# A four-layer decoder on eight cores: norm scaling moved behind products in five places, one head's keys joined early, and a new order of all queues

## Chip, cores and metric

One Trainium2 chip, all 8 cores, one program on each. A core holds 2 of the 16 sequences of the batch, and nothing passes between cores. The metric is device time in microseconds of the slowest core.

## What is computed

Twelve pre-norm sub-layers on `x` of 16 x 128 x 128 in float32, four layers (0 to 3) with three sub-layers each, all of the form `x = x + f(layernorm(x))`:

```python
def _layernorm(x, axis=-1, eps=1e-05):
    m = jnp.mean(x, axis=axis, keepdims=True)
    v = jnp.var(x, axis=axis, keepdims=True)
    return (x - m) / jnp.sqrt(v + eps)
```

In order: 0a rotary attention (16 heads of 8, causal); 0b a decaying sum over the context times the normed `x`; 0c an MLP whose two matrices are nine butterfly stages each; 1a a spectral filter (its strength comes from the first 1024 numbers of the normed `x` of batch 0) and a 24-bit code; 1b masked attention over the context; 1c a mixture of 8 linear experts, 2 chosen; 2a attention with relative positions; 2b attention over the context with relu on queries, keys and values; 2c attention plus 8 linear experts; 3a attention with unit rows and the kernel `(1 + arccos(q.k)) ** -3.2`, normalised by rows and columns; 3b attention over the context with one head of 128; 3c a mixture of 8 MLPs of width 512, 2 chosen, all computed.

## The kernel before

**Lanes.** Each core runs three lanes: A and B, one sequence each (`u` = 0, 1), and H (`u` = 2), 8 tokens of batch 0 that give the strength of 1a's filter and end after layer 0. Each engine has a class of stages (`TensorStages`, `VectorStages`, `ScalarStages`, `PoolStages`) whose methods are generators: one `yield` ends one step. Lanes and side jobs are interleaved by `ORDER` (L67), a string of digits per engine, one digit for one step of lane 0, 1 or 2 or of a side job. An engine takes its steps strictly in that order, so a step that waits holds all behind it. In TensorE's string 8 and 9 are fillers, a 128x512 bf16 product that nobody reads (L1962, L1969).

**Side jobs** run in layer 0 and shortly after: the butterfly stages are multiplied together (`up_stages`, `down_stages` on TensorE, L1933; `block_matrices` on VectorE and GpSimd, L1684 to L1697; `cross_products`, L1716, L2058), biases are split and turned (`bias_transpose`, L1989, after four small GpSimd steps), H gives the filter strength (`fractal`, ends in `circ`, L2134), and `lift_weights` (L2021) multiplies 9 pieces of 512 weight columns by a matrix that takes out the first row (needed for a constant column in `xn`).

**A normalisation** is `norm_stats`: batch statistics (L925), aggregate (L926), GpSimd's power of -0.5 (L1624), `xn = (x - mean) * rs` (L932), then TensorE's transpose (L410) and ScalarE's copy to `xnT` (L1328). Only then do the products of the sub-layer begin.

**A 16-head attention**: scores into the four banks `core` (L499, with a position product L489 before it in 2a), then per half a maximum (L1019) and the shift (L996; ScalarE's L1380 for group 1), transposes back into the banks (L508), exponentials (L1369), values (L528), output copy (L1374), transpose (L551), reciprocal and norm (L1009, L1010), addition to `x`. Both lanes share the four banks, so one lane's scores begin when the other's last exponential is done.

**3a**: project the rows (L716), squares (L1434), head norms (L1128 to L1146), transpose, cosines (L520), clip (L1153), two logarithms per half (L1463, L1465), their difference (L1159), tanh and arctan (L1473, L1478), logarithm and exponential (L1486, L1491), column sums per group of four heads (L1171 to L1174), values (L528). Tanh and arctan need another function table than logarithm and exponential (L120 is a table load). ScalarE's steps there are four per lane: `cosine_logs` twice, `angles`, `kernel_values`. **3b** comes after it: keys and values of the context (L688, L435), norm, queries (L693), scores (L699), maximum (L1195), exponential (L1507). **3c** is 64 products per lane into (L670) and 64 out of (L682) the hidden layers, in runs of four products (eight instructions).

Of the kernel before, what the change touches and what calls it, by code (L numbers as in the profile page):

```python
# [1 line left out]

# [15 lines left out]
HEADS = 16  # L18
# [50 lines left out]
        "024610636733270377177776170420211500110101010100110011010011",  # L69
    "sync":  # L70
        "00001112101",
    "tensor":
        "88888888888888880820021800802012000010000043343303a310411012121111212101121357012912071201701607"
        "169917017967010101909190997107010000011990011001110000910101011110119001019001991190101100000000"
        "919199999111111100100099900900000001101119091190191101991110109000000199910910190109110111199990"
        "010000001001000911009911911111101111910999199919999999999919199999999909909909090009099999901010"
        "919010199991901010010910010010100001010001101011111110111111111",
    "vector":
        "001212021002822822800008018881880704440101112120202020420201241202532111511121166106060606666611"
        "660666166666161001000010011111100000111001100001010000000000110100100001001111011111111111011011"  # L80
        "100111100000000000111110000011111100000101100101000001000101110100001000110000000011111010110010"
        "001011111011111100111010110101111111111000000000000110000000011111111110011000101110001010100000"
        "1011101110101111011011010101110111111",
    "scalar":
        "021000002060336333360121111211310522015051004415514051011505051010000011011101010101010000010111"
        "111100000000101110110100010101101100011001000001011101111010110101011010110101000001101000101101"
        "000101011111110111",
# [48 lines left out]
def decoder_program(nc, dram, cols, out):  # L136

    with ExitStack() as whole:
# [161 lines left out]
        ctx_sq = lane_sb("ctx_sq", [SEQ, DIM])  # L300

# [5 lines left out]
        squares = [t[:, 512:768] for t in pT]  # L307
        hidden = [t[:, 1024:1536] for t in pT]
# [12 lines left out]
        def settle(seen, u):  # L321

            per_layer = [(x_done, 1), (retained, 1), (var_ready, 3), (rstd_ready, 3), (xn_ready, 3),
# [69 lines left out]
        class TensorStages:  # L393
# [189 lines left out]
            def decay(self, u, n):  # L583
# [5 lines left out]
                self.seen.next(xn_ready[u])  # L589
# [96 lines left out]
            def single_keys_values(self, u):  # L686
                self.take_bank(KEYS_BANK, v_ready[u])
                nc.tensor.matmul(keys_bank[:, 0:128], field("L3_xattn_WkT"), ctxT[u][:, :], start=True, stop=True)  # L688
                self.values(u, "L3_xattn", ctxT, keys_bank[:, 128:256]).then_inc(kv_psum[u], 1)

            def single_queries(self, u):
                self.normed(u)
                nc.tensor.matmul(own[u][:, 0:128], field("L3_xattn_WqT"), xnT[u][:, :], start=True, stop=True)\  # L693
                    .then_inc(qk_psum[u], 1)

            def single_scores(self, u):
                self.wait(q_ready[u])
                self.seen.next(k_ready[u])
                nc.tensor.matmul(own[u][:, 0:128], plane(qk[u], 0), plane(qk[u], 2), start=True, stop=True)\  # L699
# [7 lines left out]
            def single_values(self, u):  # L707
                self.wait(attT_ready[u])
                nc.tensor.matmul(own[u][:, 0:128], attT[u][:, :], tok[u][:, 0:128], start=True, stop=True)\
                    .then_inc(y_psum[u], 1)  # L710

            def project_rows(self, u):

                self.pe.wait_ge(lifted_in, 16)
# [1719 lines left out]
```

## Time and profile before

| | |
|---|---|
| median of 3 runs | 276.97 us (276.96 to 277.82) |
| the profiled execution | 276.09 us |
| span of its slowest core (7) | 274.3 us |
| spans of all cores | 266.0 to 274.3 us |
| busy, core 7 | TensorE 225.2, VectorE 156.6, ScalarE 124.3, GpSimd 46.4 us |
| chain that ended last | TensorE 45%, VectorE 31%, ScalarE 12%, DMA 6% |

A busy TensorE here includes the fillers: 35.9 us (98 late ones) and 7.0 us (19 early ones). The chain that ended last is followed back from the last instruction, so its rows show for each moment what the end of the kernel hung on.

### The profile page before, as it was taken

Reading aid. Unit: us, or ns where it says so; the run is one execution under the profiler, and the core shown is the slowest. Engines: PE = TensorE matmul, PEld = TensorE weight load, DVE = VectorE, ACT = ScalarE, POOL = GpSimd, SP = SyncE. Lnnn points to the kernel's source line nnn. Section 1 sums busy time; section 2 is a strip of 40 time slices with the busy share of each in tenths; the row PEclk is TensorE's granted clock in tenths of the full one; section 3 lists DMA queues with packets and bytes.
Section 4 is the critical chain, followed back from the end, with each engine's and each line's share of the span. In section 5 each row is a group of like instructions: output and inputs, shape, how many; then the busy total and the mean of one; then the engine's idle time right before and its main releaser. Section 6 shows DMA issues by size and latency. Waiting matters only on the chain.

```text
span 274.3 us, 4374 instructions; the slowest of 8 cores (266.0 to 274.3 us)
## 1 busy us (share of the span) xinstructions
PE 225.2 (82%) x1641; PEld 143.0 (52%) x1641; DVE 156.6 (57%) x475; ACT 124.3 (45%) x288; POOL 46.4 (17%) x97
## 2 busy tenths in 40 slices
PE   8778869897987789899888878778585939899996
PEld 2446735663444546453544564436131315589996
DVE  2489497574476476422476666765953936525222
ACT  1105543587244313320635455235299997353331
POOL 5496704132000010300120120020000000000000
PEclk9977999999999878678999979968976886999999
DMA  5999950000000000594700000000000000000000
GB/s 118 298 346 321 333 204 0 4 0 0 0 2 0 4 0 0 223 243 171 132 2 0 4 0 0 4 0 0 2 0 0 0 1 0 2 0 2 0 12 10
DMA packets 7270, 16.73 MB, mean 61 GB/s; under 512 B 449, under 2 KB 5585, under 8 KB 6865
## 3 DMA queue, kind: packets, MB, share of 16 engines
q1 hardware_dynamic: 7250, 16.46, 19.7%
q8 instruction: 13, 0.21, 0.3%
q14 instruction: 7, 0.06, 0.1%
HBM read 13.18 MB, written 3.28 MB: 60 GB/s over the span
## 4 chain that ended last, share of the span: by engine, by line
PE 45%; DVE 31%; ACT 12%; DMA 6%; issue 3%; POOL 1%; SPq 1%; DVEq 0%; ACTq 0%
DVE hs L1019 7%; PE own L670 5%; PE core L682 5%; DVE pT L996 5%; PE core L499 5%; PE core L508 3%; PE core L489 3%; DMA first<-in_first 3%; DMA sx<-shift 2%; ACT L120 2%; DVE x_all L1101 2%; PE aside L1969 2%; DVE hs L1171 2%; ACT sx L1369 2%; DMA shift<-sx 2%
## 5 line engine op out<-in xcount | busy, mean ns | idle before, releaser
L1624 POOL TENSOR_TENSOR rs<-mv,minus_half 128x1 f32<-128x1 f32 (+1 forms) x27 | 15.0, 554 | 157.3 <-DVE mv L926 157.2
L1969 PE MATMUL aside<-warm 128*128 128x512 bf16 x98 | 35.9, 459 | 0.0
L1019 DVE TENSOR_REDUCE hs<-core 128x8 f32<-128x1024 f32 x20 | 24.3, 1217 | 14.9 <-PE core L499 14.9
L508 PE MATMUL core<-first,pT 128*128 128x128 f32 x160 | 26.3, 302 | 7.1 <-DVE pT L996 5.9
L1369 ACT ACTIVATE sx<-core 128x512 f32<-128x512 f32 x40 | 23.5, 600 | 10.7 <-PE core L508 10.5
L508 PEld LDWEIGHTS core<-first,pT 128*128 128x128 f32 x160 | 19.8, 154 | 13.5 <-DVE pT L996 11.4
L528 PE MATMUL own<-sx,v 128*32 128x128 f32 x384 | 20.2, 286 | 1.2 <-DVE v L1174 0.8
L996 DVE TENSOR_TENSOR pT<-core,hs 128x512 f32<-128x512 f32 x30 | 19.9, 684 | 0.5
L1328 ACT COPY xnT<-own 128x128 f32<-128x128 f32 (+1 forms) x24 | 6.2, 258 | 29.0 <-PE own L410 28.8
L1969 PEld LDWEIGHTS aside<-warm 128*128 128x128 bf16 x98 | 10.7, 117 | 15.8 <-issue 13.9
L1101 DVE SCALAR_TENSOR_TENSOR x_all<-core,gate,x_all 128x128 f32<-128x128 f32 x32 | 11.2, 349 | 13.2 <-PE core L682 12.8
L528 PEld LDWEIGHTS own<-sx,v 128*32 128x32 f32 x384 | 13.9, 113 | 8.8 <-issue 3.9
L410 PE MATMUL own<-first,xn 128*128 128x128 f32 (+1 forms) x24 | 7.8, 324 | 12.1 <-DVE xn L932 10.5
L1630 POOL TENSOR_TENSOR kX<-qk,first 128x512 f32<-128x512 f32 x10 | 10.4, 1039 | 40.6 <-ACT qk L1340 36.4
L670 PE MATMUL own<-xnT,later 128*128 128x128 f32 x128 | 16.8, 277 | 0.0
L932 DVE TENSOR_SCALAR xn<-x_all,mv,rs 128x128 f32<-128x128 f32 (+2 forms) x27 | 10.0, 369 | 11.7 <-POOL rs L1624 11.4
L1380 ACT ACTIVATE pT<-core,hs 128x128 f32<-128x128 f32 x40 | 11.5, 374 | 9.0 <-DVE hs L1019 9.0
L670 PEld LDWEIGHTS own<-xnT,later 128*128 128x128 f32 x128 | 15.4, 192 | 0.3
L499 PE MATMUL core<-kX,qk 32*128 32x512 f32 x80 | 13.2, 733 | 2.7 <-ACT sx L1369 1.6
L410 PEld LDWEIGHTS own<-first,xn 128*128 128x128 f32 (+1 forms) x24 | 3.6, 148 | 21.3 <-DVE xn L932 10.8
L120 ACT ACT_TABLE_LOAD x9 | 11.5, 1283 | 0.9 <-PEq L2421 0.7
L1009 DVE RECIPROCAL hs<-own 128x16 f32<-128x16 f32 (+1 forms) x11 | 2.7, 248 | 12.6 <-PE own L551 12.6
(300 smaller groups left out, 436.7 us busy)
## 6 DMA issues: line engine op xcount, KB each, us to landing
later<-in_later SPq DMA_DIRECT2D x1, 2404.5 KB, 20.1
later<-in_later SPq DMA_DIRECT2D x1, 2244.0 KB, 25.9
later<-in_later SPq DMA_DIRECT2D x1, 2048.0 KB, 31.7
sx<-shift SPq DMA_DIRECT2D x8, 256.0 KB, 5.0
shift<-sx SPq DMA_DIRECT2D x2, 768.0 KB, 4.6
shift<-pT SPq DMA_DIRECT2D x2, 768.0 KB, 3.7
blocks<-in_blocks SPq DMA_DIRECT2D x2, 576.0 KB, 10.4
stages<-in_stages SPq DMA_DIRECT2D x2, 512.0 KB, 12.0
```

Source lines behind the costliest of these rows:

```text
L120: self.act.preload_act_table_set(name)
L499: nc.tensor.matmul(by_head(bank(g)[0:n, 0:PER_GROUP * n], PER_GROUP), qk[u][rows, 0:n], masked_keys(u)[rows], start=first, stop=True).then ...
L508: last = nc.tensor.transpose(out, rows, ident)
L528: last = nc.tensor.matmul(own[u][rows:rows + 32, t * 128:t * 128 + n], v32[u][0:n, pair, 2 * b:2 * b + 2, :], sx[u][0:n, h * 128:h * 128 + ...
L670: last = nc.tensor.matmul(plane(out, c), field("L3_ffn_W1")[:, a:a + 128], xnT[u][:, :], start=True, stop=True)
L682: last = nc.tensor.matmul(pair_bank(u, e % 2)[:, 0:128], plane(hidden_of(u, e), e % FOUR * 4 + c), field("L3_ffn_W2")[:, a:a + 128], start ...
L996: nc.vector.tensor_tensor(group_heads(summed[u], g, SEQ), by_head(bank(g), PER_GROUP), per_head(minus_m, SEQ), ALU.add).then_inc(shift_rea ...
L1019: nc.vector.tensor_reduce(hs[u][:, heads], by_head(core[:, half * HALF:half * HALF + HALF], HEADS // 2), AX, ALU.max, negate=True).then_in ...
L1101: return nc.vector.scalar_tensor_tensor(out=self.x[u], in0=y, scalar=gate[u][:, e:e + 1], in1=self.x[u], op0=ALU.mult, op1=ALU.add)
L1369: nc.scalar.activation(sx[u][:, g * 512:g * 512 + 512], place, ACT.Exp, scale=HSCALE)\
L1624: nc.gpsimd.tensor_tensor(rs[u][0:n, 1:2], mv[u][0:n, 1:2], minus_half[0:n, :], ALU.pow).then_inc(rstd_ready[u], 1)
L1969: nc.tensor.matmul(aside[:, :], warm[:, 0:128], warm[:, :], start=True, stop=True)
```

## The change

**1. Norm scaling in the products' results.** In 1c, 2b, 3a and 3b the raw `x` is transposed (`x_transpose`) and multiplied by weights whose columns have been centred on the chip; the factor `rs` is applied to the product. In 0b the mean is subtracted in the product with the decayed sum, and `rs` comes in the addition.

```diff
+            def x_transpose(self, u, done=None):
+
+                self.seen.next(var_ready[u])
+                if done is None:
+                    self.wait(xn_ready[u])
+                else:
+                    self.pe.wait_ge(done, self.seen.count[done.num])
+                nc.tensor.transpose(own[u][:, :128], x_all[:, batch_columns(u)], ident).then_inc(xnT_psum[u], 1)
```

`xn_ready` now counts the last addition to `x` there. VectorE runs `stats_alone` (L925, L926) without L932. In 1c the gate logits become a `scalar_tensor_tensor` with `rs`, and one step `scale_gates` multiplies the gates by `rs`. In 2b each half has one more small step, and each shift becomes a `scalar_tensor_tensor`:

```diff
+                    if raw:
+                        yield from self.after(last)
+                        if half == 0:
+                            self.wait(rstd_ready[u])
+                        last = nc.vector.tensor_scalar(hs[u][:, heads], hs[u][:, heads], rs[u][:, 1:2], None, ALU.mult)
```

In 3a one VectorE step `unit_bias` writes the 384 projected columns, times `rs` plus bias, to SBUF, and ScalarE's squares read it from there; the rescaling after the norms has five small steps instead of six.

**2. More to lift.** `lift_weights` has 14 pieces instead of 9: three of 512 columns, one of 8 and one of 128 are centred first, then 9 as before. Seven run in layers 0 and 1, four at the start of 2c, three in 3a. `later` grows by 639 columns (0.33 MB). The `lifted_in` wait moves from 3a to 3c.

**3. 3b's keys joined early.** Keys, values, and the products of keys with the query weights and bias are made in 2a (`single_keys_values`, `single_products`); in 3b the queries product and its copy fall away:

```diff
             def single_attention(self, u):
-                yield self.single_keys_values(u)
-                yield self.norm_transpose(u)
-                yield self.single_queries(u)
-                self.wait(v_ready[u])
+                yield self.x_transpose(u)
                 yield self.single_scores(u)
```

**4. ScalarE's 3a by single operations.** `cosine_logs`, `angles` and `kernel_values` yield after every instruction: 14 steps per lane instead of 4.

```diff
                 for half in range(2):
+                    tables.use(TANH_ARCTAN)
                     self.wait(logs_diff[u])
                     steps.append(self.marked(nc.scalar.activation(self.halves(sx[u])[half], self.halves(pT[u])[half],
                                                                   ACT.Tanh, scale=0.25)))
+                    yield
```

**5. Column sums by halves**: two rounds of three instructions over 1024 columns instead of four rounds of four over 512.

**6. New `ORDER` strings** for all five queues. The fillers go from 19 and 98 to 30 and 73. Read out, with lane and sub-layer:

- TensorE, layer 0: before, B's scores come after A's whole attention and nearly all up and down stages; after, they come ahead of all of them, and the stages follow.
- TensorE, 2a: before, A's values, then B's position products and B's scores; after, B's position products stand between A's transposes, and B's scores ahead of A's values. B's keys for 3b (`SKV`) stand between A's last position product and A's scores. 2b and 2c alternate in the same way.
- TensorE, end of 3a: before, `A 3b.KV, A 3b.norm, B values 0, A 3b.q, B values 1, A 3b.scores, B values 2, A 3b.T, B values 3, A 3b.values, B output, A 3c.norm, A 3c.router, A 3c.hidden 0`; after, `A 3b.x, A 3b.scores, A 3b.T, A 3b.values, A 3c.norm, B values 0 and 1, A 3c.router, B values 2 and 3, A 3c.hidden 0`.
- ScalarE, 3a: before, `A logs 0, B norm, A logs 1, B squares, B norms, A angles, B rows, A kernel, B logs 0, B logs 1, A output, B angles, A attT, B kernel, A 3b (5 steps)`; after, `A tanh 0, tanh 1, arctan 0, B rows, A arctan 1, ln 0, ln 1, exp 0, exp 1, B log, A exp 2, exp 3, B log x3, A output, B tanh 0, A attT, B tanh 1, B arctan 0, A 3b.norm, B arctan 1, A 3b.exp, B ln 0, A 3b.attT, B ln 1, B exp 0 to 3`. The function table changes four times in both.

## Rows read from the trace of the kernel before

**Rows 1.** Spans and mean granted TensorE clock of two of the cores.
```profile
core 6: 266.0 us, clock 0.949
core 7: 274.3 us, clock 0.907
```
**Rows 2.** Chain that ended last, core 7, layer 0: start us, us, what.
```profile
44.83 0.61 DVE w_up L2058
...
53.23 0.27 DVE x_all L1037
```
**Rows 3.** Timeline, VectorE and GpSimd, layer 0: start us, us, engine, line, operation.
```profile
21.72 1.70 DVE L1691 TENSOR_TENSOR blocks<-block_mine_up,block_others_up 128x128 f32<-128x128 f32 x1
25.18 0.29 DVE L1691 TENSOR_TENSOR blocks<-block_mine_up,block_others_up 128x128 f32<-128x128 f32 x1
37.27 1.23 DVE L1019 TENSOR_REDUCE hs<-core 128x8 f32<-128x1024 f32 x1 [0.31 <-PE core L499]
...
21.59 1.26 POOL L1800 TENSOR_TENSOR wide_in<-down_mine,down_others 128x512 f32<-128x512 f32 x1
```
**Rows 4.** The same chain, filter and first masked attention.
```profile
65.75 0.86 PE core L2021 x2
...
76.37 1.15 PE core L499 x8
```
**Rows 5.** The same chain, A's normalisation ahead of 1c and its first experts.
```profile
90.82 0.31 DVE stats L925
...
91.42 0.56 POOL rs L1624
...
92.01 0.36 DVE xn L932
...
94.54 1.73 PE core L656 x2
```
**Rows 6.** VectorE's timeline: the statistics behind A's last expert of 1c.
```profile
101.99 0.29 DVE L925 BATCH_NORM_STATS2 stats<-x_all 128x6 f32<-128x128 f32 x1
```
**Rows 7.** The same chain, 2a to 2c: position products, then four of the scores.
```profile
121.55 3.47 PE core L489 x4
...
127.89 1.19 PE core L499 x8
...
139.38 1.19 PE core L499 x8
...
146.47 1.19 PE core L499 x8
...
179.96 2.09 PE core L499 x8
```
**Rows 8.** Groups of instructions by line and shape: busy us, mean ns | idle before.
```profile
L1019 DVE TENSOR_REDUCE hs<-core 128x8 f32<-128x1024 f32 x20 | 24.3, 1217 | 14.9 <-PE core L499 14.9
L996 DVE TENSOR_TENSOR pT<-core,hs 128x512 f32<-128x512 f32 x30 | 19.9, 684 | 0.5
```
**Rows 9.** ScalarE's timeline, 3a and 3b.
```profile
187.51 0.38 ACT L1434 ACTIVATE pT<-own 128x256 f32<-128x256 f32 x1
...
197.20 1.15 ACT L1463 ACTIVATE pT<-sx,first 128x1024 f32<-128x1024 f32 x1 [3.48 <-DVE sx L1153]
...
228.55 2.18 ACT L1491 ACTIVATE sx<-sx 128x512 f32<-128x512 f32 x4
...
233.62 0.37 ACT L1507 ACTIVATE sx<-own,hs 128x128 f32<-128x128 f32 x1 [1.38 <-DVE hs L1196]
```
**Rows 10.** The same chain, start of 3c.
```profile
239.35 1.85 PE own L670 x16
...
244.41 0.89 PE core L682 x8
```
**Rows 11.** Stretches: us, busy of PE, PEld, DVE, ACT, POOL, granted clock, DMA, GB/s.
```profile
204.00:231.00 27.00, 17.21 (x87) 7.58 (x87) 15.57 (x44) 26.35 (x33) 0.55 (x1) 0.75 0.00 0
...
239.30:274.30 35.00, 32.08 (x275) 30.93 (x274) 10.49 (x50) 12.43 (x28) 1.10 (x2) 1.00 0.02 5
```

More of the change, by code:

```diff
@@ L1 @@
 from contextlib import ExitStack
+from functools import partial
 import numpy as np
@@ L300, in decoder_program @@
         ctx_sq = lane_sb("ctx_sq", [SEQ, DIM])
+        single_v, single_m, single_row = ([sb(f"single_{n}{u}", [SEQ, DIM]) for u in OWN_RANGE] for n in ("v", "m", "row"))
         oT = [t[:, 0:256] for t in sx]
@@ L933, in norm_stats, with stats_alone, added @@
                     .then_inc(xn_ready[u], 1)
+                self.seen.next(xn_ready[u])
                 yield
+            def stats_alone(self, u, n=SEQ):
+                yield from self.after(nc.vector.bn_stats(stats[u][0:n, 0:6], self.x[u]))
+                nc.vector.bn_aggr(mv[u][0:n, :], stats[u][0:n, :]).then_inc(var_ready[u], 1)
+                yield
+            def added(self, u, ins):
+                ins.then_inc(xn_ready[u], 1)
+                yield
+                self.wait(xn_ready[u])
             def later_weights(self):
@@ L1122, in add_hidden_expert, with unit_bias @@
                 return self.add_expert(u, pair_bank(u, e % 2)[:, 0:128], e)
+            def unit_bias(self, u):
+                self.wait(proj_psum[u])
+                self.wait(rstd_ready[u])
+                nc.vector.scalar_tensor_tensor(out=qkv_rows[u], in0=own[u][:, 0:384], scalar=rs[u][:, 1:2],
+                                               in1=field("L3_attn_qkv_rows"), op0=ALU.mult, op1=ALU.add).then_inc(max_ready[u], 1)
+                yield
+                self.wait(max_ready[u])
             def unit_rows(self, u):
@@ L1193, in single_max @@
                 self.wait(scores_psum[u])
-                m = hs[u][:, 2:3]
-                yield from self.after(nc.vector.tensor_reduce(m, own[u][:, 0:128], AX, ALU.max, negate=True))
-                nc.vector.tensor_scalar(m, m, DIM ** -0.5, None, ALU.mult).then_inc(scores_taken[u], 1)
+                self.wait(rstd_ready[u])
+                scaled = pT[u][:, 0:128]
+                yield from self.after(nc.vector.scalar_tensor_tensor(out=scaled, in0=own[u][:, 0:128], scalar=rs[u][:, 1:2],
+                                                                     in1=single_row[u][:, :], op0=ALU.mult, op1=ALU.add))
+                nc.vector.tensor_reduce(hs[u][:, 2:3], scaled, AX, ALU.max, negate=True).then_inc(scores_taken[u], 1)
                 yield
@@ L1280, in geodesic_attention @@
             def geodesic_attention(self, u):
-                yield from self.norm_stats(u, one=True)
+                yield from self.stats_alone(u)
+                yield from self.unit_bias(u)
                 yield from self.unit_rows(u)
@@ L1432, in unit_squares @@
             def unit_squares(self, u):
-                self.wait(proj_psum[u])
-                nc.scalar.activation(squares[u], own[u][:, 0:256], ACT.Square).then_inc(h_ready[u], 1)
-                nc.scalar.copy(value_slots(u)[:, :, :, 0:HDIM], in_pairs(own[u][:, 256:384]))
+                self.wait(max_ready[u])
+                nc.scalar.activation(squares[u], qkv_rows[u][:, 0:256], ACT.Square).then_inc(h_ready[u], 1)
+                nc.scalar.copy(value_slots(u)[:, :, :, 0:HDIM], in_pairs(qkv_rows[u][:, 256:384]))
             def unit_norms(self, u):
@@ L1553, in relu_attention @@
                 yield self.take_queries(u, ACT.Relu)
-                yield from self.attention(u)
+                yield from self.attention(u, rs[u][:, 1:2])
             def mixture_and_attention(self, u):
@@ L1743, in decoder_program @@
             pieces = [(at, min(512, n_lifted - at)) for at in range(0, n_lifted, 512)]
+            centred_at, turned_at = (cols["later"][name][0] for name in ("L3_attn_w_qkvT", "L3_xattn_WqT"))
+            centred = [(at, min(512, turned_at - at)) for at in range(centred_at, turned_at, 512)] + [(turned_at, DIM)]
             @block.gpsimd
@@ L2181, in lift_copies @@
                 def lift_copies():
-                    for i, (at, n) in enumerate(pieces):
+                    for i, (at, n) in enumerate(centred + pieces):
                         act.wait_ge(lift_psum, i + 1)
```

273 lines of the change are left out of this document (156 added, 117 removed).

## The prediction

> **What bounds the kernel now.** I read the spans first: cores that do the same work differ by 8.3 us, and the longest has the lowest granted clock [rows 1]. So the time is that of an unlucky core, and TensorE's clock is a cost of its own. Then the chain that ended last, from end to start. From 239.35 on it is TensorE alone: products in runs of eight instructions, 0.89 us a run, TensorE's clock at full speed (2.4 GHz) and busy for 32.08 of 35.00 us [rows 10, 11]. The change touches none of these runs. What it can move is the time at which A's 3c starts, 239.35. Ahead of that, from 204 to 231, ScalarE is busy for 26.35 of 27.00 us with both lanes' 3a [rows 11]. From the last exponential of B's kernel (228.55 + 2.18 = 230.7 [rows 9]) to 239.35 are another 8.6 us: they hold A's 3b, whose exponential stands at 233.62 [rows 9], B's column sums and A's last norm. So A, long finished with 3a, waits for ScalarE to finish B. From 128 to 180 the bound is a ring through the shared banks: one lane's scores to the other's take 146.47 - 139.38 = 7.09 us [rows 7], of which VectorE has two maxima of 1.22 and three shifts of 0.68, 4.5 us [rows 8]. Where no other lane covers it, a norm lies whole on the chain: statistics 0.31, aggregate 0.20, power 0.56, `xn` 0.36 and the gaps, 90.82 to 92.37, 1.55 us [rows 5]. Layer 0 is a mix of all queues; the mark there is lane H's end at 53.23 + 0.27 = 53.5 [rows 2], which starts the filter strength.
>
> **The change part by part.** I follow the new order of all queues, each instruction with its duration of before, and compare five marks.
>
> *Layer 0, -4.7 us.* B's first maximum is at 37.27 [rows 3]; in the new order B's scores need A's exponentials and B's spread keys only, and the maximum starts at about 26.8. That isn't yet a gain for H. GpSimd now stands idle until B's keys (23.0), and behind them it still has some 10.4 us of block, cross and bias steps (the additions 1.26 each [rows 3]), so the last bias part is ready at about 34.2, and TensorE waits for it in front of five up products. These end with their copies at about 38.9. VectorE then has the four crossing steps in one piece, 4.3 us with B's output between, and ends them at 43.7; before it ended at 44.83 + 0.61 = 45.4 [rows 2]. From there before took 8.1 us to H's end, because H's normed rows came late; after, H's rows are ready at 44.6, and turn, copy, hidden product, gelu, output and addition take some 5.1. H ends at 48.8 instead of 53.5. 0b without `xn` gives 0.36 per lane, part of this. The larger load of `later` costs nothing: the first lift stands at about 39, and before the same piece had landed by 30. That holds if no queue adds a wait; at worst the layer gives nothing.
>
> Here a row bears on the estimate: the same 128x128 addition of two SBUF tensors took 1.70 us at 21.72, beside a GpSimd addition of 1.26 us that had begun just before, and 0.29 alone [rows 3]. The Trainium skill (SBUF — State Buffer, Who interferes with whom) says that a VectorE instruction with two SBUF inputs and a GpSimd one that reads SBUF block each other, whoever starts first. The trace agrees. By that rule a further collision on H's path costs 1.4 us, and the layer gives -3.3 with one; the sum goes without it.
>
> *Filter and first attention, -1.4 us.* The strength's chain is the same, but two of its TensorE steps stood behind lift pieces; that gives 0.6. Two lifts of 0.86 and one of 0.66 lay on the chain between 65.75 and 76.37 [rows 4]; one stays, under a norm. Against it the position table's two steps (0.65 each) now stand among 1a's on VectorE. Net 0.8.
>
> *1c, -2.9 us.* A's `x` is transposed at once after its addition. The products no longer wait for statistics, power and `xn`, but the logits still wait for statistics and power (1.2 of the 1.55 us). What goes is `xn` 0.36, and transpose, copy and router, about 1.2, which now run beside statistics and power; the logits also move ahead of B's norm step. That is 2.3 at the logits. `scale_gates` adds 0.25 (bounds from this trace 0.15 to 0.35, its small steps). With B's additions put between A's experts the statistics of 101.99 [rows 6] come 2.5 earlier in this step, and A's position products 2.9, as B's experts no longer stand in front of A's projections at half clock (the pair at 94.54 took 1.73 [rows 5]).
>
> *2a, +0.8 us.* The wait for the DMA ahead of 121.55 keeps its length; keys, values and products of 3b lie under it, except B's keys and values, 0.65 us at full clock and 1.3 at half, which stand in front of A's scores. I take 0.8: the four position instructions there took 3.47 us, so the clock is about to rise [rows 7].
>
> *A's 2a scores to A's first logarithm of 3a, -3.0 us.* Before: 127.89 to 197.20, 69.3 us [rows 7, 9]. New order, from A's scores as 0: B's position products are done under A's transposes, B's scores at 9.0 instead of 11.5; A's 2b scores at 17.0 (18.6), B's at 25.8 (28.2). In 2b the norm is off the path, but VectorE, the ring's bound, gets back two small steps of about 0.2 per lane and loses `xn` 0.36: no gain from its sum. The three shifts become a form with two operations. At 128 columns such a form takes 0.35 against 0.29; at 512 this trace shows none, so I bound the extra by 0 and 0.24 each and take 0.06. Four lifts then stand in 2c: A's scores at 39.5 (37.3), later than before, but B's at 46.4 (52.1), because B is no longer held by A's experts. From then on both lanes' experts share VectorE, A's `x` is done at 56.7 (51.4), and 3a needs only 9.6 us from there to the first logarithm instead of 17.9: the squares no longer wait behind B's exponentials (A's stood until 187.51 [rows 9]), `x` is transposed at once, one rescaling step is gone. `unit_bias` adds about 0.6 (0.42 to 0.75, between 256 and 512 columns), and a lift of 0.86 stands in front of the projection. First logarithm at 66.3.
>
> *3a's end, -3.2 us.* ScalarE's work stays: about 13.1 us per lane, four table loads of 1.28. Its stretch from A's first logarithm to B's last exponential was 33.4; I get 35.4, because A's norm copy, exponential and copy of 3b now stand between B's arctan and exponentials. But A's 3b is then over before B's kernel is, and from B's last exponential to A's first 3c product there are 3.6 us (half a column sum's round, B's four value steps) instead of 8.6. One step is bad: `A 3c.xn` stands behind B's first column sum, about 1.2 us. It is in the sum. Halves instead of groups save two rounds' small steps (about 0.5 each) per lane, but the first value product waits 1.2 longer: nothing.
>
> *3c, 0.* TensorE bound as now; B's 3b fits between A's hidden products with less than 0.5 us of stall.
>
> Sum: -4.7 - 1.4 - 2.9 + 0.8 - 3.0 - 3.2 = -14.4. A walk leaves out what no row names. The ring shows how much: scores 1.19, two maxima 2.43 and three shifts 2.05 [rows 7, 8], with the last transposes and the last exponential (about 1.0), make 6.7 of 7.09. My walk has part of these gaps, so over the 111 us from 127.9 to 239 I take 3.3 us back, and 0.7 for layers 0 and 1: -10.4. Profiled execution 276.09 - 10.4 = 265.7; the median of the runs is 0.9 above that execution, so **266.6 us**.
>
> **Rivals.**
> *The whole sum comes* (no step takes anything back): 276.97 - 14.4 = 262.6. For it: each mark was followed through all queues. Against: the ring's 0.4 us.
> *Layer 0 gives nothing*: GpSimd's 10 us behind B's keys hold TensorE longer than I find, and the filter strength starts as before. 266.6 + 4.7 = 271.3. Against: the last up copy may come 1.7 us later before that happens.
> *A's 3b doesn't come ahead* (the change doesn't do what it says): one of its ScalarE steps is not ready at its place, holds B's arctans or exponentials, and the 3.2 come back. 269.7. Against: A's column sums by halves end 0.8 us before ScalarE reaches A's output copy in my walk; that is thin.
> *Norms were hidden, queues cancel out*: 276 to 277.8.
> *Slower: 3c starts at half clock.* Fillers fall by 25, and while ScalarE works on 3a TensorE is granted 0.75 on average [rows 11], that is 1.2 GHz part of the time, after stretches in which it stood idle. At 1.2 GHz the eight instructions of a score group took 2.09 us against 1.19 [rows 7], so a 3c run would take some 0.8 more. With 10.4 us saved, this decides from 13 of 32 runs on; at 16 runs the time is 266.6 + 12.8 = 279.4. Against: six fillers and B's values still stand in front of the first run, and the clock was full from 239.30 on.
>
> **How the numbers follow.** Forecast 0.33, whole sum 0.22, layer 0 nothing 0.20, 3b not ahead 0.11, cancel out 0.05, slower 0.09. About 0.3% is what a measurement of this kernel can tell from no change. Faster 0.86, same 0.05, slower 0.09. The range reaches from below the whole sum (shift and collision bounds, 2 us) to above layer 0's failure (2 us): 260.5 to 273.
>
> **What would show it.** H's last addition at 49 to 50; B's first maximum near 27; A's 2a scores near 120; 3c's first run near 229 on core 7, some 3.6 us behind B's last exponential, A's 3b exponential between B's arctan and logarithm; 3c still some 35 us to the end. Wrong if a new wait stands in front of 3b on ScalarE, if TensorE waits for GpSimd in layer 0 past 36, or if the clock row falls in 3c.

## The result, and the profile after

The changed kernel takes 265.72 us (median of 4 runs, 265.18 to 266.89) against 277.39 us for the kernel before beside it: ratio 0.958, 95% interval 0.954 to 0.963. Forecast was 266.6. Measured again beside the last experiment (`x_anchor`), the same kernel took 266.91 us, ratio 0.966 (0.960 to 0.973). Its profiled execution took 266.89 us, its slowest core is now core 0. In some executions, whatever the kernel, the cores of one die show a lower clock and the time is longer: the ratios leave these out, the medians in us do not. I call a norm *folded* where its scaling has moved behind the product, and *unfolded* where `xn` is made first.

The spans of the changed kernel's slowest and fastest core; they answer to [rows 1]:

```profile
core 0: 265.0 us, clock 0.916
core 1: 258.8 us, clock 0.921
```

VectorE's timeline in the changed kernel, core 0, layer 0, where [rows 2, 3] had B's maximum at 37.27 and H's addition at 53.23:

```profile
26.75 1.23 DVE L1052 TENSOR_REDUCE hs<-core 128x8 f32<-128x1024 f32 x1 [0.75 <-PE core L511]
...
42.72 0.70 DVE L2136 TENSOR_TENSOR w_up<-up_mine,up_others 128x516 f32<-128x516 f32 x1
...
48.27 0.28 DVE L1078 TENSOR_TENSOR x_all<-x_all,own 8x128 f32<-8x128 f32 x1 [0.90 <-PE own L430]
```

ScalarE's timeline there, end of 3a, where [rows 9] had A's exponential of 3b (now L1577) at 233.62, behind B's last exponentials (now L1560):

```profile
193.69 1.15 ACT L1524 ACTIVATE pT<-sx,first 128x1024 f32<-128x1024 f32 x1 [2.83 <-DVE sx L1215]
...
221.68 0.40 ACT L1577 ACTIVATE sx<-pT,hs 128x128 f32<-128x128 f32 x1
...
224.32 2.17 ACT L1560 ACTIVATE sx<-sx 128x512 f32<-128x512 f32 x4
```

B's maximum comes 10.5 us earlier, H ends 5.0 us earlier (core 0 against core 7 of before; 4.5 between the medians below), and A's 3b is done with ScalarE before B's last exponentials start. One stretch ran at a lower clock than before. These are stretches of the changed kernel (us, busy of PE, PEld, DVE, ACT, POOL, granted clock): the filter, the error correction of 1a, ScalarE's stretch in 3a, and 3c, which answers to [rows 11]:

```profile
48.60:60.10 11.50, 8.78 (x56) 6.21 (x54) 8.65 (x47) 8.22 (x21) 4.07 (x6) 1.00 0.00 0
60.10:73.00 12.90, 12.47 (x45) 5.96 (x47) 5.30 (x18) 2.47 (x8) 0.55 (x1) 0.60 0.00 1
193.70:226.50 32.80, 19.43 (x92) 7.82 (x92) 19.24 (x43) 32.61 (x45) 1.65 (x3) 0.79 0.00 1
...
229.70:265.00 35.30, 32.42 (x277) 31.18 (x277) 11.19 (x50) 11.98 (x27) 1.10 (x2) 1.00 0.02 5
```

From 60 to 73 the granted clock is 0.60: TensorE ran most of the time at 1.2 GHz. Before, that part ran at 2.4 GHz on every core.

To compare runs, I cut each profiled execution at eight marks and take the median of the eight cores: end of H's last addition; end of the copy that finishes the filter; A's first maximum in 1b; A's first maximum in 2a; A's first logarithm; end of B's last exponential; start of 3c's first hidden product; end of its last product. Medians of parts don't add up to the median of the whole.

| us | H ends | filter | to 1b | to 2a | to logarithm | ScalarE's stretch | to 3c | 3c |
|---|---|---|---|---|---|---|---|---|
| before | 52.9 | 12.6 | 11.4 | 52.0 | 64.3 | 33.3 | 8.5 | 32.6 |
| changed | 48.4 | 11.5 | 14.0 | 51.1 | 66.1 | 32.9 | 3.1 | 33.0 |
| `x_layer0` | 52.4 | 13.7 | 14.0 | 48.8 | 66.0 | 32.8 | 3.2 | 33.0 |
| `x_norm0b` | 51.2 | 11.5 | 12.2 | 48.8 | 66.0 | 32.8 | 3.2 | 32.9 |
| `b_order` | 51.1 | 14.7 | 11.4 | 52.5 | 65.1 | 37.3 | 4.1 | 36.6 |
| `x_norms12` | 47.8 | 11.5 | 14.0 | 52.9 | 74.6 | 32.8 | 3.3 | 33.6 |
| `x_keys_late` | 47.8 | 11.5 | 14.0 | 50.9 | 65.4 | 36.6 | 3.1 | 38.3 |
| `x_tail` | 48.3 | 11.5 | 14.0 | 51.4 | 65.7 | 32.1 | 12.8 | 32.7 |
| `x_mid_old` | 48.5 | 11.5 | 11.8 | 48.2 | 72.7 | 32.8 | 3.1 | 33.0 |
| `x_warm` | 48.8 | 11.5 | 11.7 | 48.9 | 66.6 | 32.8 | 3.2 | 33.0 |
| `x_lift_early` | 47.3 | 12.0 | 12.8 | 51.1 | 65.1 | 32.8 | 3.2 | 32.9 |
| `x_warm2` | 47.9 | 11.5 | 11.8 | 47.8 | 65.8 | 32.8 | 3.2 | 32.9 |
| `x_best` | 47.6 | 11.5 | 11.7 | 47.1 | 66.2 | 32.8 | 3.2 | 33.0 |
| `x_anchor` (changed, again) | 48.3 | 11.5 | 14.0 | 50.0 | 66.3 | 32.9 | 3.1 | 33.0 |

The gain stands at both ends: -4.5 and -1.1 up to the filter, -5.4 and -0.4 around the end of 3a. The middle gives back: +2.6 in 1a, +1.8 between 2a's first maximum and the first logarithm. So my first theory was that the order is all and the folded norms are worth nothing. The experiments reject it.

### The profile page after: what moved, and what is told of

Same layout as the page of the kernel before. It is cut to its first block, busy times and chain, and to the rows that moved or that the text cites. A ratio compares the mean times of both kernels' runs of the same rounds, so it can differ in the third digit from the quotient of the medians.

```text
span 265.0 us, 4370 instructions; the slowest of 8 cores (258.8 to 265.0 us)
## 1 busy us (share of the span) xinstructions
PE 220.0 (83%) x1641; PEld 139.2 (53%) x1641; DVE 154.3 (58%) x448; ACT 125.4 (47%) x295; POOL 46.8 (18%) x97
## 4 chain that ended last, share of the span: by engine, by line
PE 51%; DVE 24%; ACT 17%; DMA 3%; issue 3%; POOL 0%; SPq 0%; DVEq 0%; ACTq 0%; POOLq 0%
DVE hs L1052 6%; PE own L682 6%; PE core L694 5%; PE core L520 5%; PE core L501 4%; PE core L511 4%; PE aside L2034 3%; DMA sx<-shift 3%; PE core L2100 3%; DVE x_all L1155 3%; PE own L540 3%; DVE pT L1029 3%; ACT sx L1430 2%; ACT L121 2%; PE aside L2041 2%
## 5 line engine op out<-in xcount | busy, mean ns | idle before, releaser
L520 PE MATMUL core<-first,pT 128*128 128x128 f32 x160 | 24.6, 287 | 7.1 <-DVE pT L1029 5.8
L2041 PE MATMUL aside<-warm 128*128 128x512 bf16 x73 | 26.3, 452 | 0.0
L520 PEld LDWEIGHTS core<-first,pT 128*128 128x128 f32 x160 | 18.0, 145 | 12.9 <-DVE pT L1029 8.9
L540 PE MATMUL own<-sx,v 128*32 128x128 f32 x384 | 18.8, 280 | 2.1 <-DVE v L1233 2.1
L1029 DVE TENSOR_TENSOR pT<-core,hs 128x512 f32<-128x512 f32 x24 | 16.0, 683 | 0.3
L2041 PEld LDWEIGHTS aside<-warm 128*128 128x128 bf16 x73 | 8.3, 118 | 12.3 <-issue 10.5
L501 PE MATMUL core<-sx,first 128*128 128x512 f32 x16 | 11.4, 852 | 3.6 <-DMA sx<-shift 3.6
L1441 ACT ACTIVATE pT<-core,hs 128x128 f32<-128x128 f32 x32 | 9.1, 371 | 7.8 <-DVE hs L1052 7.8
L511 PE MATMUL core<-kX,qk 32*128 32x512 f32 x80 | 11.4, 638 | 1.1 <-ACT sx L1430 0.5
L121 ACT ACT_TABLE_LOAD x9 | 11.5, 1283 | 0.9 <-PEq L2501 0.7
L948 DVE TENSOR_SCALAR xn<-x_all,mv,rs 128x128 f32<-128x128 f32 (+2 forms) x16 | 7.6, 482 | 6.3 <-POOL rs L1694 6.3
L1435 ACT COPY sx<-own 128x256 f32<-128x256 f32 (+1 forms) x13 | 4.6, 357 | 13.4 <-PE own L540 13.3
## 6 DMA issues: line engine op xcount, KB each, us to landing
blocks<-in_blocks SPq DMA_DIRECT2D x2, 576.0 KB, 10.5
```

What stands on the lines that cost most here:

```text
L121: self.act.preload_act_table_set(name)
L501: nc.tensor.matmul(bank(g), ident, dshift[u][:, g * 512:g * 512 + 512], start=True, stop=False)
L511: nc.tensor.matmul(by_head(bank(g)[0:n, 0:PER_GROUP * n], PER_GROUP), qk[u][rows, 0:n], masked_keys(u)[rows], start=first, stop=True).then ...
L520: last = nc.tensor.transpose(out, rows, ident)
L540: last = nc.tensor.matmul(own[u][rows:rows + 32, t * 128:t * 128 + n], v32[u][0:n, pair, 2 * b:2 * b + 2, :], sx[u][0:n, h * 128:h * 128 + ...
L1029: nc.vector.tensor_tensor(group_heads(summed[u], g, SEQ), by_head(bank(g), PER_GROUP), per_head(minus_m, SEQ), ALU.add).then_inc(shift_rea ...
```

## The experiments

### The order and the norms, each without the other

`x_layer0`: layer 0's steps in the old order, everything else kept. The changed kernel's `ORDER` prefix up to `B 0c.out` is replaced, on each engine. With it the early fillers fall from 30 to 19, and the position table goes back to its early place:

```diff
 # TensorE, layer 0, by steps
-A scores, H scores, A values, B scores, B transposes, up and down stages between B's and H's values
+A scores, H scores, A values, up and down stages, B scores, B transposes
```

> The changed kernel with layer 0 in the relative order of the kernel before on all four engines, up to the last step of B's hidden products (19 instead of 30 warm-up products, blocks and masks as before, the position table early again); 0b keeps its folded norm, and what stands behind layer 0 keeps the new order. Order theory: H's last addition ends near 52.9 again instead of 48.5, total 269.5 to 271. Folding theory: the folded norm of 0b carries part of it; H's last addition then ends near 50 to 51 and the total is 267 to 268.

272.09 us, ratio 0.982 (0.975 to 0.988): 5 to 6 us lost, more than either theory said. H ends at 52.4 although 0b's norm is still folded, and the filter, with the table's steps in it, takes 13.7 instead of 11.5. The order is needed; what of the loss comes from the fillers and the table is not separated.

`x_norm0b`: the reverse, the new order with 0b's norm unfolded (the step that uses it is changed to match).

```diff
             def retention(self, u, n):
-                yield from self.stats_alone(u, n)
+                yield from self.norm_stats(u, False, n)
```

> The changed kernel with the norm of layer 0's retention computed on VectorE again, right behind its aggregate, in all three lanes (three operations more); nothing else is moved. In the run that had the new order without any folded norm H's last addition ended at 51.1 and the filter took 14.7, in the run with the old order and this norm folded 52.4 and 13.7; the changed kernel has 48.4 and 11.5. Joint theory: this one norm carries most of what the new order of layer 0 gives, since its operation waits for GpSimd behind blocks and masks there; H's last addition ends at 50.5 to 51.5, total 268 to 269. Order theory: three operations of 0.3 us and two waits for GpSimd: H ends at 49 to 49.7, total 266.3 to 267.

268.83 us, ratio 0.971 (0.966 to 0.977), as the joint theory had it: 3.1 us above the changed kernel's first result and 1.9 above its second, whose interval it overlaps. H ends at 51.2, 2.8 later in the median. That median hides two cases. On four cores (0, 1, 6, 7) B's maximum to H's end takes 24.0 to 24.1 us; in the changed kernel it takes 21.8 to 22.2 on all eight. So three instructions of nominally 0.3 us cost some 2.1 us. On the other four it takes 25.4 to 26.3: there the granted clock also fell to 1.2 GHz, at 47.2 to 47.6 us. Part of the loss comes back in 1a (12.2 instead of 14.0), where the clock was low for less time on seven of the eight cores. VectorE's timeline on core 1 shows the first case:

```profile
31.63 0.20 DVE L943 BATCH_NORM_AGGREGATE mv<-stats 128x2 f32<-128x9 f32 x1
32.70 1.28 DVE L949 TENSOR_SCALAR xn<-x_all,mv,rs 128x128 f32<-128x128 f32 x1 [0.87 <-POOL rs L1691]
```

VectorE waits 0.87 for GpSimd's power, then `xn` takes 1.28 instead of 0.36 [rows 5], and the next lane's norm waits again (0.65). In layer 0 the new order leaves little to cover these.

`b_order`: the kernel before with the new order of layer 0 and of the end of 3a only, ScalarE's single operations included. Two things could not be separated: the position table keeps its old, early place, and B's keys of 3b stand behind A's gate bias in 3c.

```diff
-                yield self.angles(u)
-                yield self.kernel_values(u)
+                yield from self.angles(u)
+                yield from self.kernel_values(u)
 # and ORDER: layer 0 and 3a/3b/3c as in the changed kernel
```

> The kernel before with nothing of the change but its order: layer 0 of all four engines as in the changed kernel, and in layer 3 ScalarE's geodesic work handed out by single operations, with A's single-head attention between B's operations and A's steps ahead of B's column sums. Norms, weights, keys, sums by quarters and the nine lifts stay those of the kernel before, and so does the order from layer 1 to 2c. Order theory: H's last addition near 48.5 (before 52.9), the distance from B's last exponential to 3c's first product near 3.1 (before 8.5), and layer 1's error correction stays at full clock since its lifts and fillers are there (11.4): total 277.5 - 4.5 - 5.4 = 267.6, down to 266 if the crossing's 1.0 comes too. Folding theory: without the folded norms, the early keys and the sums by halves the order gives only about half: 271 to 273.

280.42 us, ratio 1.016 (1.009 to 1.023): slower than before. Both expectations miss, mine by 13 us. The distance to 3c falls from 8.5 to 4.1, so the order does what it is for; but H ends at 51.1 (49.1 to 53.1 by core), the filter takes 14.7 with the table's steps in it, ScalarE's stretch grows by 4.0 and 3c by 4.0. The order alone is a loss in the form that could be built; the table's and the late keys' places have their part in it.

### The early keys

`x_keys_late`: the changed kernel with 3b's keys and products made late.

```diff
             def single_attention(self, u):
+                yield self.single_keys_values(u)
+                yield self.single_products(u)
                 yield self.x_transpose(u)
```

> The changed kernel with the keys and values of 3b and their products with the query weights made late again: A's behind its output product of 3a (ScalarE's four copies ahead of A's norm of 3b, between B's operations), B's behind A's gate bias of 3c. Order theory: A's four copies (about 1.2 us) stand in ScalarE's stretch and on A's chain into 3c, 2a is free of 2.4 us of such work: total +0 to +1.5, 265.7 to 267.2, the distance from B's last exponential to 3c's first product up from 3.1 to 4 to 5. Folding theory: the early keys are what lets A's attention slip between B's operations; without them the distance returns to 6 to 8.5 and the total to 269 to 271.

275.66 us is the median of six executions; the ratio, 0.988 (0.977 to 0.999), rests on two of them, 271.48 and 274.09 us. So some 5 to 8 us are lost, about what the folding theory said or somewhat more, and far from the order theory's 1.5 at most. ScalarE's timeline on core 0 shows one half of it, in the stretch where ScalarE is the bound:

```profile
215.89 0.37 ACT L1565 ACTIVATE qk<-own,later 128x128 f32<-128x128 f32 x1 [1.84 <-PE own L430]
216.16 0.26 ACT L1566 COPY single_v<-own 128x128 f32<-128x128 f32 x1
217.79 0.28 ACT L1570 ACTIVATE single_m<-own 128x128 f32<-128x128 f32 x1 [1.38 <-PE own L710]
217.96 0.27 ACT L1571 ACTIVATE single_row<-own 128x128 f32<-128x128 f32 x1
218.12 1.06 ACT L1537 ACTIVATE sx<-pT 128x1024 f32<-128x1024 f32 x1
```

Two waits for TensorE, 3.2 us, and four copies, with B's tanh queued behind: the stretch is 3.7 longer, and `b_order` has the same (its waits are 1.19 and 0.88 on core 3). The other half is in 3c, 38.3 instead of 33.0 in the median, where B's keys share a bank with A's gate bias. On cores 0 and 1, at full clock, it is 35.4; on the other six the granted clock fell for 3.4 to 10.2 us within 3c. `b_order` has its keys there too. So slipping A's 3b into B's kernel pays because no round trip to TensorE is left in it.

`x_tail`: the old order at the end of layer 3, norms and keys kept (VectorE's and TensorE's steps go back likewise).

```diff
 # ScalarE, end of 3a, by steps
-B tanh 1, B arctan 0, A 3b.norm, B arctan 1, A 3b.exp, B ln 0, A 3b.attT, B ln 1, B exp 0 to 3, A 3c.norm, B output
+B tanh 1, B arctan 0, B arctan 1, B ln 0, B ln 1, B exp 0 to 3, A 3b.norm, A 3b.exp, A 3b.attT, B output, B attT, A 3c.norm
```

> The changed kernel with the end of layer 3 in the order of the kernel before: A's norm, exponential and transposed copy of 3b behind B's last exponential on ScalarE, B's column sums and normalisation ahead of A's 3b and 3c steps on VectorE, B's value products ahead of A's on TensorE; norms stay in the products' results. Order theory: the distance from B's last exponential to the first hidden product of 3c goes back from 3.1 towards the 8.5 us of the kernel before, less what the removed query product and copy of 3b save (about 1): total 269 to 271. Folding theory: what shortened this distance is that 3b has no key, value and query step left, not the order; then the total stays within 1 us of 265.7.

274.39 us, ratio 0.989 (0.982 to 0.997). The distance is 12.8, above even the 8.5 of before. Part of that is my edit: thirteen late fillers stayed in A's chain, which is then the bound; two groups of them take 2.31 and 1.46 us. Without these it would be some 9, an estimate that leaves the clock as it was. The clock has its part too: TensorE's timeline on core 0 has it idle for 7.64 us, and its granted clock was 0.50 from 215.2 to 232.3.

```profile
224.01 1.10 PE L540 MATMUL own<-sx,v 128*32 128x128 f32 x16 [7.64 <-DVE v L1233]
```

So the order's sign is shown, its size is not.

### 1c and 2b

`x_norms12`: two of the five norms unfolded, 1c's and 2b's; the first lines are those of 2b.

```diff
             def relu_attention(self, u):
-                yield from self.stats_alone(u)
+                yield from self.norm_stats(u)
                 self.keys_elsewhere(u)
-                yield from self.attention(u, True)
+                yield from self.attention(u)
```

> The changed kernel with two of the five norms scaled as in the kernel before, those of 1c and of 2b: the norm's scaling and subtraction on VectorE ahead of the transpose, plain router, expert and shift operations (the scaling of the gates and the two scalings of the maxima are gone with it). Nothing else is moved. The prediction's sum had 2.9 for 1c and most of the 3.0 between A's scores of 2a and A's first logarithm for these: undoing them would then cost 3.5 to 5.9, total 269 to 271.5. Order theory: what a folded norm saves on VectorE it spends on waits for the products, so undoing it costs 0 to 1.5, total 265.7 to 267.2.

278.28 us, ratio 1.007 (1.003 to 1.012): the whole gain and more is gone, where I expected at most 5.9 us. 2 to 3 of it lie in 1c (to 2a 52.9 instead of 51.1, or 50.0 in `x_anchor`), within the spread of the cores there; 8.5 is 2b. TensorE's timeline, core 0, from B's values of 2a:

```profile
143.88 0.45 PE L413 MATMUL own<-first,xn 128*128 128x128 f32 x1 [4.26 <-DVE xn L948]
144.12 1.92 PE L520 MATMUL core<-first,pT 128*128 128x128 f32 x8
```

and the chain there:

```profile
142.09 0.56 POOL rs L1693
...
142.68 1.06 DVE xn L948
```

In the new order A's transpose stands on TensorE's queue ahead of B's transposes of 2a, which are long ready. Raw `x` holds them for 1.53 us in the changed kernel; normed `x` holds both lanes for 4.26 us, and behind that stall the eight transposes take 1.92 us instead of 1.04: the clock has fallen too (granted 0.67 from 139.24 to 146.04). It comes to 4.6 us up to A's maximum of 2b (22.5 instead of 17.9) and 4.1 up to that of 2c (26.3 instead of 22.2, both core 0), of which B's own norm has its part.

`x_mid_old`: is the folded norm also worth this in the old order? Base is `x_warm2` (below).

```diff
 # TensorE, 2b and 2c, by steps
-A 2b.scores, B 2a.values, A transposes 0 and 1, B 2b.x, B 2b.queries, B 2b.scores, A values, B transposes, B values, four lifts, A 2c
+A 2b.scores, B 2a.values, A transposes, A values, B 2b.x, B 2b.scores, A 2c.router, B transposes, two lifts, A 2c.scores, B values
```

> The run with 22 fillers, and on all four engines the steps from A's maxima of 2a to B's 2c back in the order of the kernel before (A's 2b and 2c ahead of B's), with the folded norms and early keys kept; of the four lifts that stood ahead of A's scores of 2c two stay there and two go ahead of B's. Folding theory, that a norm scaled in the products' results shortens A's chain in any order: with the old order the stretch from A's scores of 2a to A's first logarithm was 64.3 with norms on VectorE, so it comes to 60.5 to 62.5 here instead of 65.8, total 258 to 260. Joint theory, that folding and the new order serve only each other: the old order gains nothing from folded norms, 64 to 67 here, total 261 to 263.5.

266.66 us, ratio 0.963 (0.958 to 0.967), against 0.949 for its base, and above both expectations. The old order brought ten more late fillers with it (105 instead of 95). From 2a's maximum to the logarithm it takes 72.7 in the median and 71.4 where the clock stays full (core 3): 7.1 more than the 64.3 of the kernel before, with the same order, unfolded norms and no lifts there. From A's maximum of 2a to that of 2b it took 18.5 or 18.6 us on seven cores, and 18.6 on core 0 of the kernel before; to B's maximum of 2b it took 28.5 on core 3, and 28.3 before. So in the old order 2b's fold gains nothing there, which speaks against "a fold gains in any order". The loss lies behind: 3.4 up to A's maximum of 2c, 1.3 from there to B's, 2.2 from there to the logarithm. How it shares out between lifts, added fillers and B's steps stays open.

### TensorE's clock in 1a

`x_warm`: eight fillers in the error correction, four ahead of the filter's third product and four singly behind later products (the lines below show the first four).

```diff
 "tensor", each 9 a late filler, 6 the filter's third product, 5 the position table
- ...70161709 650101...
+ ...70161709 9999 650101...
```

> The changed kernel with eight more 128x512 products of ones in layer 1's error correction: four ahead of the third product of the fractal filter, where TensorE idles 1.75 us at 57.5 (core 0), and one behind each of B's latents, A's code product, B's checksums and A's code sum. Nothing else is moved. Clock theory: in the changed kernel TensorE was busy only 2.0 of the 4 us from 56 to 60, its granted clock was then 0.50 to 0.67 from 61 to 71, and the products of this part took 0.60 us instead of 0.38. With the gap filled the clock stays at 1.00, and from the end of the filter to A's first maximum of 1b it takes about 11.5 us instead of 14.0: total about 263.3 instead of 265.7 (ratio to the kernel before 0.950). Rival, the order theory: these 2.6 us come from the order of the lifts and the position table in this part, the low clock only goes with them; then the fillers stand in the way of the products and the time is 265.7 to 266.7.

263.94 us, ratio 0.953 (0.947 to 0.958). TensorE's timeline in the changed kernel, then the same stretch with the fillers (core 0 of both):

```profile
59.25 0.49 PE L2084 MATMUL core<-first,fractal_tile 128*128 128x128 f32 x2 [1.75 <-DVE fractal_tile L2208]
...
61.29 0.76 PE L623 MATMUL own<-xnT,circ 128*128 128x128 f32 x2
```
```profile
59.60:71.40 11.80, 10.75 (x54) 4.76 (x54) 5.75 (x21) 2.43 (x8) 1.10 (x2) 1.00 0.00 1
```

TensorE waited 1.75 us for the filter and was busy 1.99 of the 4 us from 56 to 60; then the clock fell. With the gap filled the clock stays at 1.00 and this part takes 11.7 instead of 14.0, on every core. The clock theory holds; the order theory (no gain) falls. The ratios alone wouldn't show it, as their intervals touch; this part does. Before, it took 11.4, so the fillers give back 2.3 of the 2.6. The Trainium skill (TensorE: Matmul & The Clock Gate, Part 1) says that a monitor gates the array's clock by how busy TensorE has lately been; the trace agrees: busy 1.99 of 4 us before the clock fell, 10.75 of 11.80 where it stayed full.

`x_lift_early` moves two lifts out of 2c, with five fillers more in the error correction and four late ones taken out: 265.23 us, ratio 0.955 (0.948 to 0.961), a little above both expectations.

```diff
 "tensor", each 7 a lift
- ...70161709 650101... and four 7 ahead of A's 2c
+ ...7016170979 65010101..., one 7 behind A's code sum, one ahead of A's 1b queries, two ahead of A's 2c
```

> The changed kernel with the lifts numbered 5 to 8 drawn forward into the filter and the error correction (the seventh ahead of the filter's third product, the eighth behind A's code sum, the ninth ahead of A's queries of 1b), with six fillers beside them (five at new places) and four late fillers taken out; 2c keeps two lifts instead of four. Clock theory: as for the run with fillers alone, the 2.6 us of the error correction come back; the two lifts that leave 2c (1.0 us of TensorE each, on the chain there) give another 0 to 2: total 261.5 to 263.5. Rival, that lifts in 2c cost nothing since VectorE's maxima wait for other things there: the same as with fillers alone, 263.3, or, if the lifts stand in the way in 1b, 264 to 265.

Two lifts out of 2c give 0.6 from 2a to the logarithm where the clock stays full (65.1 instead of 65.7), and against `x_warm` they cost 1.6 in the filter and 1a. No gain is left.

`x_warm2`: 14 more fillers in 1b to 2a.

```diff
-...10000091 901090... ...11111110 010001...
+...10000091 999 901090... ...11111110 999 010001..., eight more likewise
```

> The run with eight fillers in the error correction, and 14 more where TensorE still waits in 1b to 2a: three ahead of A's first transposed scores of 1b, two ahead of A's and one ahead of B's transposed output of 1b, one ahead of B's transpose and one ahead of its router of 1c, three ahead of B's transpose of 2a and three ahead of A's first skewed scores. Clock theory: in the run with eight fillers the granted clock still fell to 0.50 to 0.70 for 4 to 16 us between 92 and 124, at another place on each core, each time behind a stretch with TensorE busy under 3 of 4 us; from A's first maximum of 1b to that of 2a it took 46.8 to 50.0 us by core. With the gaps filled it takes 46 to 47 on every core: total 260.5 to 262. Rival: the waits there are for VectorE and for the skewing transfers, the low clock falls into slack; then 263.5 to 264.5.

262.08 us, ratio 0.949 (0.943 to 0.954). From 1b's maximum to 2a's it takes 45.7 on the best core, whose clock is now full throughout (the line below), but still 50.8 on another: two cores keep their clock there, six still lose it, most of them for a shorter time.

```profile
71.10:116.80 45.70, 40.77 (x343) 24.12 (x343) 26.32 (x77) 17.20 (x52) 4.25 (x6) 1.00 0.30 94
```

### A version that beats both

`x_best`: `x_warm2` with two of the lifts of 2c in 2a, in the places of five fillers. `x_anchor` is the changed kernel beside it, unedited.

```diff
 "tensor", 2a
- ...B selfproj 99, A SKV ... A SPROD 999, A skew 0...
+ ...B selfproj 7, A SKV ... A SPROD 7, A skew 0...
```

> The changed kernel itself, with no edit, beside the next run: every theory expects the ratio of the first result again, 0.958 (0.954 to 0.963), with 14.0 us and a granted clock near 0.60 in layer 1's error correction.

> The run with 22 fillers, with two of the four lifts that stand ahead of A's scores of 2c drawn forward into 2a in place of five fillers: one ahead of the product of A's single keys, one ahead of A's first skewed scores, where TensorE waits 0.7 us and more for the skewing transfer. If a lift costs on A's chain in 2c alone (1.0 us of TensorE each, half of it seen when two were drawn into layer 1): from A's scores of 2a to A's first logarithm 64.7 instead of 65.8, total 261. Rival: in 2a each lift holds a bank until ScalarE has copied it, the skewed scores wait 0.3 to 1 us, and nothing is gained: 262 to 262.5.

260.65 us, ratio 0.943 (0.938 to 0.947), against 266.91 us and 0.966 (0.960 to 0.973) for the changed kernel beside it. The intervals don't meet. The lifts' own part in the total isn't shown: to the logarithm it takes 66.2, not the 64.7 expected, and the interval of `x_warm2` overlaps. Where the clock stays full (core 2) it takes 65.1 instead of 65.7, as in `x_lift_early`; the total came as forecast, its reason didn't. What is shown is the gain of fillers and lifts together over the changed kernel, and that of the fillers alone in `x_warm2`, whose interval doesn't meet that of `x_anchor`.

## Why the prediction was right, and where it missed

The time is 0.9 us off, and most marks came. But several terms were mis-sized, and they offset each other: the filter with the first attention by +2.9, A's way from 2a to the logarithm by +4.8, 3a's end by -2.6, against 4.0 taken back without a part that shows it. So that the total came so near is in part luck. The measures of the gain differ too: 10.4 was forecast; the median core's span fell by 8.8 (270.9 to 262.1), the profiled execution by 9.2, the median of the executions by 11.7. Point by point:

- *Layer 0, -4.7*: measured -4.5. B's maximum 26.75 (26.8 predicted), the crossing's end 43.4 (43.7), H's end 48.55 (48.8). But I priced 0b without `xn` at 0.36 per lane; `x_norm0b` shows some 2.1 for all lanes at full clock, and 2.8 in the median. I priced an instruction, not its wait for GpSimd and its collision.
- *Filter and first attention, -1.4*: the filter gave -1.1 (0.6 predicted), the rest +2.6 instead of -0.8. This step failed. I counted the removed lifts as freed path, and they were also what kept TensorE busy. I had put the clock rival into 3c; there the clock is 1.00, and it fell in 1a, by fillers and lifts taken out. Price 2.3 (`x_warm`). Even at full clock this part takes 11.7 against 11.4, so the 0.8 didn't come; nor does it follow from the prediction's own numbers (0.86 + 0.86 + 0.66 - 0.65 - 0.65 is 1.1, and 0.2 if the one that stays is left out).
- *1c, -2.9, and 2a, +0.8*: together -2.1, measured -0.9 in the first profile and -2.0 in the second (`x_anchor`: 50.0). The cores spread over 6 us here, from the places where the clock falls. Undoing 1c costs 2 to 3 in the medians. Nothing contradicts the term; with that spread, nothing shows it either.
- *A's 2a scores to A's first logarithm, -3.0*: I found 66.3 from the start of the scores and core 0 took 193.69 - 126.80 = 66.9. The walk was good: from A's maximum of 2a, B's of 2b came at 25.9 (25.8 predicted for the scores), A's of 2c at 40.1 (39.5), B's at 47.4 (46.4). The base was not: 69.3 was core 7's, a core with a fallen clock; six of eight took 64.2 to 64.3 from the maximum on. Against the median this part is 1.8 slower. And "no gain from its sum" for 2b's norm was wrong as a price of the fold: without it the new order loses 8.5.
- The three shifts' extra 0.06 each: the new form took 0.747 against 0.683. As taken.
- *3a's end, -3.2*: measured -5.8. The distance to 3c is 3.1 (3.6 predicted). The stretch became 0.4 shorter, not 2.0 longer: A's 3b adds 1.1 us of work, but the waits of 0.55 and 0.50 that core 0 had before are filled, and it is busy 32.61 of 32.80. I had added the new work and left the old waits in.
- *3c, 0*: +0.3.
- *The 4.0 taken back*, laid mostly to the ring's gaps: no part shows it there. It paid for the clock and for the base I had wrong.
- *Rivals*: layer 0 gave its gain; A's 3b came ahead; 3c started at full clock. The rule of the Trainium skill (SBUF — State Buffer, Who interferes with whom) to which I gave 1.4 us of layer 0 did strike there, but H kept its gain: the same addition took 0.54, 0.27 and 0.52 in the changed kernel, while another VectorE operation (L1754) at 22.36 took 0.92 instead of 0.27 beside a GpSimd product that ran from 21.91 to 23.13. It struck on the filter's chain as well. There an addition of one column took 1.03 us beside GpSimd's spreading of keys, which ran from 56.67 to 57.82, in the chain of results that TensorE then waited for:

```profile
56.81 1.03 DVE L2199 TENSOR_TENSOR fractal_tile<-fractal_tile 128x1 f32<-128x1 f32 x1
```

  Without such a neighbour the same line takes 0.15 (`x_layer0`). The kernel before had a like collision in this chain (0.92 at 63.97), so it is no new cost of the change.

## What to carry over

Folding a norm into its product is worth little by the instructions it removes and much by what the freed order may then do: where they were tried one without the other (layer 0, 2b, the end of layer 3), neither gained in the total, and each part undone by itself cost 2 to 12 us. All five folds in the old order throughout were not run. Cost such a pair together, and look for what is queued behind the instruction that needs the result. Work taken off TensorE between two of its waits may cost its clock for the next ten microseconds: wherever an edit removes fillers or background products, read the granted clock of the stretch behind. And take the base of each part from the median core, not from the slowest.

## What was not expected of the hardware

- `xn`, a `tensor_scalar` of 128x128 with one SBUF tensor read, took 0.36 alone [rows 5] and 1.06 in `x_norms12` from 142.68 on, beside GpSimd's spreading of keys. GpSimd's timeline there:

```profile
142.61 1.04 POOL L1699 TENSOR_TENSOR kX<-qk,first 128x512 f32<-128x512 f32 x1
```

  A norm's power is done on the same engine that then blocks its scaling. The Trainium skill (SBUF — State Buffer, Who interferes with whom) says that a `tensor_scalar` can enter a mode that takes the port pair shared with GpSimd, and whoever issues first keeps it for the whole instruction. The trace agrees: 142.61 + 1.04 = 143.65, and `xn` ends at 143.74.
- In the changed kernel TensorE's clock fell on all cores at the same step behind a gap of 1.7 to 2.0 us in 1a. In `x_anchor` it did so on seven of eight; core 7, with a gap of 1.76, lost it later and for less time. In 1b to 2a it fell at different steps on different cores, with the same program: in `x_warm2` 45.7 to 50.8 us for the same work.
